# A gated block with routed experts: x loaded once, weights issued from another queue, each half batch routed alone

## The edit

Five things: x is loaded once, half by half, into `xall`, and serves both norm and residual; w1, w2 and b2 are issued by the sync queue behind x instead of by ScalarE; the unused tiles share one dummy region of 128 rows instead of seven, with the row of such a tile clamped in the table; all halves are routed alone (eight groups), with `row_gates` and `scatter` of a half one iteration earlier; and the buffers `wg` and `th` are gone, their results being written over `sq`, and `junk` is half as large.

```diff
-GROUPS = [((u, u + 1), u + 3) for u in range(0, HALVES // 2, 2)] + [((u,), u + 2) for u in range(HALVES // 2, HALVES)]
+GROUPS = [((u,), u + 2) for u in range(HALVES)]
...
@@ sync
-            load_xa(0)
+            def load_x(u):
+                sp.dma_start(xall[:, H * u:H * u + H, :], half_x(u)).then_inc(ld_x[u], 16)
+
+            load_x(0)
             sp.dma_start(wmod[:, :], wmod_d).then_inc(S["ld_wmod"], 16)
-            load_xa(1)
-            load_xr(0)
-            load_xr(1)
+            for u in range(1, HALVES):
+                load_x(u)
+            sp.dma_start(w1[:, :].rearrange("p (e f) -> p e f", e=E), w1_d.rearrange("e d f -> d e f")).then_inc(S["ld_w1"], 16)
+            sp.dma_start(w2[:, :].rearrange("p (e c d) -> p e c d", e=E, c=FC),
+                         w2_d.rearrange("e (c p) d -> p e c d", p=P)).then_inc(S["ld_w2"], 16)
+            sp.dma_start(b2[:, :], b2_d.rearrange("e d -> (e d)").unsqueeze(0).to_broadcast([P, E * D])).then_inc(S["ld_b"], 16)
             sp.wait_ge(S["consts"], CONSTS)
-            sp.dma_start(rows_d[E * REGION:E * REGION + DUMMY * P, :].rearrange("(j p) c -> p j c", p=P),
-                         pad_row[:, :].unsqueeze(1).to_broadcast([P, DUMMY, ROW])).then_inc(S["dummy_out"], 16)
-            load_xa(2)
-            ...
+            sp.dma_start(rows_d[E * REGION:E * REGION + P, :], pad_row[:, :]).then_inc(S["dummy_out"], 16)
@@ gpsimd
             for m in range(-1, HALVES):
-                head = 3 if m + 1 < HALVES else H
-                run_at(m - 4, lambda u: scatter(u, range(0, head)))
-                if m == HALVES - 1:
-                    scatter(m - 3, range(H))
+                run_at(m - 3, lambda u: scatter(u, range(0, 3)))
                 run_at(m + 1, gated)
                 run_at(m + 1, norm_pow)
                 run_at(m - 1, shift2)
                 run_at(m + 2, shift1)
                 run_at(m, rstd2_of)
-                run_at(m - 4, lambda u: scatter(u, range(head, H)))
+                run_at(m - 3, lambda u: scatter(u, range(3, H)))
                 run_at(m + 3, rstd1_of)
@@ scalar
             def square(u):
                 act.wait_ge(S["h1_d"], u + 1)
-                wait_for(act, S["wg_d"], u - 1)
+                wait_for(act, S["out2_d"], u - 1)
                 act.activation(half(sq, u), half(h1, u), ACT.Square).then_inc(S["sq_d"], 1)
             def tanh(u):
                 ...
-                act.activation(half(th, u), half(wg, u), ACT.Tanh, scale=GELU_C * GELU_A).then_inc(S["th_d"], 1)
+                act.activation(half(sq, u), half(sq, u), ACT.Tanh, scale=GELU_C * GELU_A).then_inc(S["th_d"], 1)
             def norms(u):
                 ...
+                wait_for(act, S["ss_d"], u)
...
-            act.dma_start(w1[:, :]...); act.dma_start(w2[:, :]...); act.dma_start(b2[:, :]...)
             for m in range(-1, HALVES):
-                if m == HALVES - 1:
-                    row_gates(m - 3)
+                run_at(m - 3, row_gates)
                 ...
-                if m % 2 == 0:
-                    run_at(m - 3, row_gates)
                 router_at(m, router_exp)
-                if m % 2 == 1 and m < HALVES - 1:
-                    run_at(m - 3, row_gates)
@@ vector
-                dve.wait_ge(ld_xr[u % 2], 16 * (u // 2) + 16)
...
-                tab(dve.scalar_tensor_tensor(tile_row[:, WINDOW:], ek[:, :], float(REGION), rk2[:, :], ALU.mult, ALU.add))
-                tab(dve.tensor_scalar(tile_exp[:, WINDOW:], ek[:, :], float(E - 1), None, ALU.min))
+                tab(dve.scalar_tensor_tensor(rkr[:, :], ek[:, :], float(REGION), rk2[:, :], ALU.mult, ALU.add))
+                dve.tensor_scalar(tile_exp[:, WINDOW:], ek[:, :], float(E - 1), None, ALU.min)
+                tab(dve.tensor_scalar(tile_row[:, WINDOW:], rkr[:, :], float(E * REGION), None, ALU.min))
@@ tensor
-                if g == 2:
+                if g == HALVES // 2:
                     pe.wait_ge(S["cnt0_ok"], 1)
...
-                    pe.wait_ge(S["pl_d"], 2)
-                    pe.wait_ge(S["hots_d"], 2)
+                    pe.wait_ge(S["pl_d"], HALVES // 2)
+                    pe.wait_ge(S["hots_d"], HALVES // 2)
```

More of the change, by code:

```diff
@@ L43 @@
 REGION = TOKENS + P
-DUMMY = TILES - TOKENS // P
 H2, X1, GG, TOK = 0, D, 2 * D, 3 * D
@@ L77, in sem @@
             return ctx.enter_context(nc.semaphore(name))
-        rows_d = nc.dram_tensor("expert_rows", [E * REGION + DUMMY * P, ROW], f32, kind="Internal").ap()
+        rows_d = nc.dram_tensor("expert_rows", [E * REGION + P, ROW], f32, kind="Internal").ap()
         out_rows = out_d.rearrange("b t d -> (b t) d")
@@ L117, in build @@
         gmag = sb("gmag", [B, 2, D])
-        xa = sb("xa", [P, NT, D])
-        xr = sb("xr", [P, NT, D])
+        xall = sb("xall", [P, B * NT, D])
         st1 = sb("st1", [P, NT, 6])
@@ L130, in build @@
         sq = sb("sq", [P, NT, D])
-        wg = sb("wg", [P, NT, D])
-        th = sb("th", [P, NT, D])
         out2 = sb("out2", [P, NT, D])
         og = sb("og", [P, NT, D])
-        junk = sb("junk", [P, NT, D])
+        junk = sb("junk", [P, H, D])
         ss = sb("ss", [P, NT])
@@ L200, in build @@
         pad_at = sb("pad_at", [1, E], i32)
+        rkr = sb("rkr", [1, LATE])
         tb = [sb(f"tb{s}", [P, ROW]) for s in range(SLOTS)]
@@ L235, in build @@
         S = {n: sem(n) for n in names}
-        ld_xa = [sem(f"ld_xa{i}") for i in range(2)]
-        ld_xr = [sem(f"ld_xr{i}") for i in range(2)]
+        ld_x = [sem(f"ld_x{u}") for u in range(HALVES)]
         rows_out = [sem(f"rows_out{i}") for i in range(RING)]
@@ L291, in window @@
                 table[0:1, bass.ds(i * WINDOW, WINDOW)]
-            top = E - 1 if table is tile_exp else E * REGION + (DUMMY - 1) * P
+            top = E - 1 if table is tile_exp else E * REGION
             _, values = nc.values_load_multi_w_load_instructions(
@@ L323, in _ @@
             sp.dma_start(c4[:, :], c_d).then_inc(S["ld_c"], 16)
[L325 to L333, removed]
-            load_xa(0)
-            sp.dma_start(wmod[:, :], wmod_d).then_inc(S["ld_wmod"], 16)
-            load_xa(1)
-            load_xr(0)
-            load_xr(1)
-            sp.wait_ge(S["consts"], CONSTS)
-            sp.dma_start(rows_d[E * REGION:E * REGION + DUMMY * P, :].rearrange("(j p) c -> p j c", p=P),
-                         pad_row[:, :].unsqueeze(1).to_broadcast([P, DUMMY, ROW])).then_inc(S["dummy_out"], 16)
-            load_xa(2)
[L344 to L348, removed]
+            def load_x(u):
+                sp.dma_start(xall[:, H * u:H * u + H, :], half_x(u)).then_inc(ld_x[u], 16)
+            load_x(0)
+            sp.dma_start(wmod[:, :], wmod_d).then_inc(S["ld_wmod"], 16)
+            for u in range(1, HALVES):
[4 more added lines that the diff above has]
+            sp.dma_start(b2[:, :], b2_d.rearrange("e d -> (e d)").unsqueeze(0).to_broadcast([P, E * D])).then_inc(S["ld_b"], 16)
+            sp.wait_ge(S["consts"], CONSTS)
+            sp.dma_start(rows_d[E * REGION:E * REGION + P, :], pad_row[:, :]).then_inc(S["dummy_out"], 16)
             def load(i, slot, at):
@@ L552, in normed1 @@
                 wait_for(act, S["hm1_d"], u - 1)
-                normed(u, lambda t: xa[:, H * (u % 2) + t, :], xn1, rstd1, nbias1, S["xn1_d"])
+                normed(u, lambda t: xall[:, H * u + t, :], xn1, rstd1, nbias1, S["xn1_d"])
             def normed2(u):
@@ L580, in norms @@
                 wait_for(act, S["ssc_d"], u - 1)
+                wait_for(act, S["ss_d"], u)
                 for t in range(H):
                     at = H * (u % 2) + t
-                    ins = act.activation(junk[:, at, :], out2[:, at, :], ACT.Square, accum_out=ss[:, at:at + 1])
+                    ins = act.activation(junk[:, t, :], out2[:, at, :], ACT.Square, accum_out=ss[:, at:at + 1])
                 ins.then_inc(S["ss_d"], 1)
@@ L730, in stats1 @@
             def stats1(u):
-                dve.wait_ge(ld_xa[u % 2], 16 * (u // 2) + 16)
+                dve.wait_ge(ld_x[u], 16)
                 wait_for(dve, S["pw1"], u - 1)
-                stats(u, lambda t: xa[:, H * (u % 2) + t, :], st1, mv1, var1, S["bn1"], S["mv1_d"], S["var1_d"], S["nb1"])
+                stats(u, lambda t: xall[:, H * u + t, :], st1, mv1, var1, S["bn1"], S["mv1_d"], S["var1_d"], S["nb1"])
             def bias1(u):
@@ L749, in gelu_in @@
                 dve.wait_ge(S["sq_d"], u + 1)
-                wait_for(dve, S["th_d"], u - 1)
-                dve.scalar_tensor_tensor(half(wg, u), half(sq, u), 1.0 / GELU_A, half(h1, u), ALU.add, ALU.mult)\
+                dve.scalar_tensor_tensor(half(sq, u), half(sq, u), 1.0 / GELU_A, half(h1, u), ALU.add, ALU.mult)\
                    .then_inc(S["wg_d"], 1)
@@ L757, in gelu_out @@
                 wait_for(dve, S["on_d"], u - 1)
-                dve.scalar_tensor_tensor(half(out2, u), half(th, u), 1.0, half(h1, u), ALU.add, ALU.mult)\
```

(3 more changed lines are left out.)

## The computation

```python
mod = (silu(c) @ wmod).reshape(4, 6, 1, 128)            # sa, ca, ga, sb, cb, gb; |ga|, |gb| at least 0.25
h = layernorm(x) * (1 + ca) + sa
out = gelu(h); on = out / norm(out)
ema_sim = on @ ema
seq_sim = max over s < t of on[t] . on[s]               # first row: ema_sim
gate = 1 - alpha + alpha * exp(-tau * (w * seq_sim + (1 - w) * ema_sim))
x = x + ga * out * gate
h = layernorm(x) * (1 + cb) + sb
logits = h @ router_W + router_b
e = argmax(logits)                                      # top-1
x = x + gb * softmax(logits)[e] * (relu(h @ W1[e] + b1[e]) @ W2[e] + b2[e])
```

## Baseline

| | us |
|---|---|
| three runs | 253.42, 254.26, 256.72 |
| span of the profiled execution, first to last instruction | 250.5 |
| TensorE busy (share of span) | 188.2 (75%) |
| VectorE busy | 177.1 (71%) |
| ScalarE busy | 137.1 (55%) |
| GpSimd busy | 137.5 (55%) |
| mean granted TensorE clock | 0.900 |
| DMA: bytes moved | 28.72 MB |

### Profiler output for the unedited kernel

The page is one execution under the profiler, slowest core; times in us unless marked ns, Lnnn a source line. Parts: engine busy times, 40 slices in busy tenths (PEclk is TensorE's granted clock), DMA queues, the critical chain, the costliest instruction groups (busy, mean ns, idle before and its releaser), DMA issues.

```text
span 250.5 us, 4660 instructions
## 1 busy us (share of the span) xinstructions
PE 188.2 (75%) x1113; PEld 139.2 (56%) x1114; DVE 177.1 (71%) x610; ACT 137.1 (55%) x386; POOL 137.5 (55%) x155
## 2 busy tenths in 40 slices
PE   1790469869898498989775345989989898989940
PEld 0140244435456254556444334878989898989930
DVE  3640336998899969798999374987878787878750
ACT  2320848576767586857482182266656565656610
POOL 8330433565747489886847757735363535353540
PEclk9999999995999959965999575599999999999995
DMA  5979711111202021221104913694343435353200
GB/s 151 304 242 330 225 43 43 42 43 44 78 7 82 4 97 42 104 66 63 66 32 150 294 54 128 235 306 138 122 132 113 136 99 143 110 153 97 65 2 0
DMA packets 22729, 28.72 MB, mean 115 GB/s; under 512 B 3210, under 2 KB 18352, under 8 KB 22712
## 3 DMA queue, kind: packets, MB, share of 16 engines
q1 hardware_dynamic: 16280, 15.32, 20.6%
q0 software_dynamic: 3296, 8.46, 9.4%
q10 hardware_dynamic: 3136, 4.75, 6.2%
HBM read 17.08 MB, written 11.89 MB: 116 GB/s over the span
## 4 chain that ended last, share of the span: by engine, by line
PE 36%; DVE 18%; ACT 13%; POOL 12%; issue 11%; ACTq 5%; DMA 2%; POOLq 1%; DVEq 0%; SPq 0%
PE banks L1193 13%; PE banks L1185 13%; ACT xn L547 5%; ACTq L657 4%; POOL expert_rows L484 4%; PE banks L1134 4%; ACT junk L583 3%; DVE rows L793 3%; POOL rstd L442 2%; PE banks L1178 2%; POOL h L458 2%; DVE mx L773 2%; POOL rows L462 2%; DMA wmod<-in_L_wmod 2%; ACT mods L564 1%
## 5 line engine op out<-in xcount | busy, mean ns | idle before, releaser
L521 POOL DMA_INDIRECT out_x<-ob,tok x39 | 38.3, 982 | 42.8 <-DVE ob L924 41.0
L1134 PE MATMUL banks<-onT 128*128 128x512 f32 (+3 forms) x96 | 44.8, 602 | 5.8 <-DVE mx L773 3.8
L1185 PE MATMUL banks<-h2s,w1s 128*128 128x128 f32 x312 | 44.2, 288 | 0.0
L1193 PE MATMUL banks<-w,hid 128*128 x312 | 42.5, 280 | 1.9 <-ACT hid L644 1.9
L484 POOL DMA_INDIRECT expert_rows<-rows,pos x32 | 33.7, 1052 | 13.7 <-issue 7.9
L644 ACT ACTIVATE hid<-hidb 128x512 f32<-128x512 f32 x39 | 24.6, 630 | 30.3 <-DVE hidb L912 30.2
L1185 PEld LDWEIGHTS banks<-h2s,w1s 128*128 128x128 f32 x312 | 40.4, 202 | 0.3
L1193 PEld LDWEIGHTS banks<-w,hid 128*128 128x128 f32 x312 | 38.7, 195 | 2.4 <-issue 2.3
L912 DVE TENSOR_TENSOR hidb<-banks,b 128x512 f32<-128x512 f32 x39 | 26.9, 691 | 8.1 <-PE banks L1185 6.4
L1134 PEld LDWEIGHTS banks<-onT 128*128 128x128 f32 x96 | 18.7, 227 | 20.3 <-issue 11.0
L773 DVE TENSOR_REDUCE mx<-banks 128x1 f32<-128x128 f32 (+7 forms) x32 | 24.0, 751 | 6.3 <-PE banks L1136 5.9
(11 more groups left out here) (173 smaller groups left out, 332.5 us busy)
## 6 DMA issues: line engine op xcount, KB each, us to landing
tb<-expert_rows SPq DMA_DIRECT2D x39, 194.0 KB, 2.4
xa<-in_L_attn_x SPq DMA_DIRECT2D x8, 256.0 KB, 2.7
xr<-in_L_attn_x SPq DMA_DIRECT2D x8, 256.0 KB, 2.7
w<-in_L_ffn_W ACTq DMA_DIRECT2D x1, 2048.0 KB, 9.2
expert_rows<-pad_row SPq DMA_DIRECT2D x8, 194.0 KB, 3.9
expert_rows<-pad_row SPq DMA_DIRECT2D x1, 1358.0 KB, 7.1
out_x<-ob,tok POOLq DMA_INDIRECT x39, 2.3
b<-in_L_ffn_b ACTq DMA_DIRECT2D x1, 512.0 KB, 16.1
```

The lines of the kernel that those rows point to most:

```text
L521: pool.indirect_dma_start(out_rows, bass.IndirectOffsetOnAxis(ap=tok[slot][:, :], axis=0), ob[slot][:, :], None, bounds_check=last_row, oo ...
L1134: ins = pe.matmul(p_sim[t % 2][:, c:c + w], mine, onT[:, c:c + w], start=True, stop=not last)
L1185: ins = pe.matmul(p_hid[slot % 2][:, c * P:(c + 1) * P], w1s[slot % 2][:, c * P:(c + 1) * P], h2s[slot % 2][:, :], start=True, stop=True)
L1193: ins = pe.matmul(p_y[slot % 2], hid[slot % 2][:, c * P:(c + 1) * P], w2[:, bass.ds(expert(2) * (FC * D) + c * D, D)], start=(c == 0), sto ...
```

## Measured

Run time went down by 3.1%.

The changed kernel takes 245.69 us (median of four runs, 244.75 to 247.66) against 254.74 us for the kernel before, measured with it: a ratio of 0.9694, 95% interval 0.9641 to 0.9746. The profiled spans are 243.8 and 250.5 us.

What follows compares the result with a forecast made beforehand. The prediction took VectorE as nearly full in the eight iterations and TensorE as setting the pace in the expert tiles. It summed 254.3 - 10.5 + 4.6 - 4 = 244.4 us and predicted 244.5 us, range 237 to 251.

Steps and rivals of the forecast that it cites:

- First step: Prologue: with weight and bias issues off ScalarE, the first half's tanh waits only for its own input; 10.5 us off.
- The allowance for other limits: Prologue: 10.5 us credited of the 11.17 us issue time, allowing for small loads sharing DMA engines with more traffic.
- Second step: Early-half iterations: routing halves alone costs VectorE 4 x 3.3 us instead of 2 x 4.3; plus 4.6 us.
- Nearly all on the path: Iterations: nearly all the added 4.6 us of routing lengthens the kernel, as VectorE has little idle time there.
- Third step: Last iteration: four of GpSimd's scatters move an iteration up, 5 us off there; 4 us counted in all.
- the smaller dummy write and the kept x count as nothing: Whole kernel: these two parts of the change were given no effect on the time.
- The way to "not faster": Scatter delays in five iterations, 6 us routing, 4 us prologue given back: 253 us; within 2% 0.13, slower by over 2% 0.04.

## Afterwards

### Why the prediction was right

The measured 245.69 us lies 1.2 us above the 244.5 us that was forecast, and inside the range of 237 to 251.

**Main cause.** ScalarE no longer issues the expert weights and bias. Before, its third bulk issue, the bias, held it for 11.17 us while the tanh of the first half waited; from 16.6 to 26.0 us VectorE, ScalarE and GpSimd computed nothing. With these three issues put back on ScalarE in the changed kernel it took 255.26 us, 0.7% more than the kernel before; with nothing but these three issues moved, the kernel before fell by 4.25% to 243.05 us. The other parts together bring nothing and cost about 1%.

**First step, the prologue: 10.5 us off. Right in kind, 1.4 us too large.** The first tanh came 9.10 us earlier (26.02 to 16.92), and that lead was whole at the fourth half. The allowance for other limits was too small: once ScalarE was free, the tanh waited 2.02 us for its own input from VectorE. This could be read ahead of time from VectorE's timeline of the kernel before:

```profile
15.89 0.69 DVE L751 SCALAR_TENSOR_TENSOR wg<-sq,h 128x512 f32<-128x512 f32 x1
```

This is the product that the tanh reads. It was through at 16.58 us, 9.44 us ahead of the 26.02 us at which the tanh started, so no more than that was to be had. A stall is worth its length less the time until the next thing would have been ready.

**Second step, routing each half alone: 4.6 us on. The iterations grew by 5.1 us, but not by the cost that was counted; that the two are near is luck.** The step said that the two longest operations of a group would halve with half the elements, so that a single group costs VectorE 3.3 us, where a double one costs 4.3. In three of the four early groups they did not: they take 0.82 and 1.20 us on 32 elements, where 64 took 0.79 and 1.19 (in the other, 1.03 and 0.19). These are not their own durations. VectorE and GpSimd of the kernel after, 57.6 to 61.4 us, the lines of the other engines left out:

```profile
57.61 1.94 POOL L447 TENSOR_TENSOR rows<-hm,mods 128x512 f32<-128x512 f32 x1
57.74 0.69 DVE L719 TENSOR_TENSOR hm<-xn,mods 128x512 f32<-128x512 f32 x1
...
58.56 0.19 DVE L794 TENSOR_REDUCE lmax<-lg 128x4 f32<-128x32 f32 x1
58.78 0.82 DVE L796 TENSOR_TENSOR lz<-lg,lmax 128x32 f32<-128x32 f32 x1
59.51 1.26 POOL L443 TENSOR_TENSOR h<-hm,mods 128x512 f32<-128x512 f32 x1
59.63 1.20 DVE L799 SCALAR_TENSOR_TENSOR cand<-lz,exp_less 128x32 f32<-128x32 f32 x1
60.86 0.19 DVE L802 TENSOR_REDUCE cmin<-cand 128x4 f32<-128x32 f32 x1
```

`lz` ends at 59.60 us, when GpSimd's first operation ends (59.55), and `cand` ends at 60.83, when its second does (60.77). The reduction `lmax`, with one input, takes 0.19 us in the middle of GpSimd's first operation. At 121 us, with GpSimd idle, the same two operations on the same shapes are as short:

```profile
121.39 0.19 DVE L796 TENSOR_TENSOR lz<-lg,lmax 128x32 f32<-128x32 f32 x1
121.61 0.19 DVE L799 SCALAR_TENSOR_TENSOR cand<-lz,exp_less 128x32 f32<-128x32 f32 x1
```

The Trainium skill, page "SBUF — State Buffer", section "SBUF: two separate sides", says that VectorE and GpSimd share a port pair as an exclusive lock, that a VectorE operation with two inputs in SBUF needs it against a GpSimd operation that reads SBUF, and that whoever starts first blocks the other for its whole instruction. The rows here agree: 0.19 us free, 0.82 and 1.20 us behind GpSimd. It also goes the other way: `hm`, with two inputs, takes its usual 0.69 us, and it is the GpSimd operation beside it that takes 1.94 us where it takes 1.26 us elsewhere.

So the step was mis-sized per group: counted in the same way, three single groups held VectorE about 4.1 us each and one 3.4 us, and two more groups should have cost near 7 us (an estimate). They cost less, because GpSimd also holds VectorE up in the iterations without a group. There it was the small `var`, with one input. VectorE of the kernel before, in such an iteration, held up and free:

```profile
68.79 1.15 DVE L728 TENSOR_SCALAR var<-mv 128x4 f32<-128x4 f32 x1
...
71.16 0.17 DVE L728 TENSOR_SCALAR var<-mv 128x4 f32<-128x4 f32 x1
```

In the kernel after every `var` of these iterations takes 0.17 us, as `lz` and `cand` now stand where GpSimd's operations fall. From the second to the eighth half VectorE's busy time grew from 69.99 to 74.27 us, by 4.3 us: near the 4.6 us of the sum, by errors that cancel.

Nor were these 4.3 us the whole of the growth. TensorE's clock made up much of it. The fourth half's iteration grew most, from 12.57 to 16.71 us, at a granted clock of 0.80 where it stood at 0.98. The first eight of its sixteen similarity matmuls, kernel after:

```profile
61.49 2.48 PE L1107 MATMUL banks<-onT 128*128 128x512 f32 x4
...
63.87 2.88 PE L1107 MATMUL banks<-onT 128*128 128x512 f32 x4
```

In the kernel before these took 1.32 and 1.51 us. The clock was 0.50 (the lower of TensorE's two levels) from 61.49 to 66.64 us, and 1.00 over the same matmuls before. The sixteen took 9.48 us for 6.49, and the chain of waits of the kernel after goes through them, so up to 3.0 of the 5.1 us are the clock's (an estimate). With halves 0+1 and 2+3 routed together again this iteration still took 14.01 us, at 0.88. "Nearly all on the path" is not shown either: in a kernel with every half routed alone and the scatters where they were, VectorE was busy 4.1 us more than with the old grouping (73.96 for 69.85) and the iterations 3.2 us longer, with the clock at 0.78 for 0.89 mixed in.

**Third step, scatters out of the last iteration: 4 us off. The stretch named lost 4.04 us, and 1.5 us came back right behind it.** The last iteration up to the shift of the seventh half went from 20.33 to 16.29 us. The next stretch went from 8.73 to 10.24 us. GpSimd there, kernel before and then after:

```profile
141.95 1.04 POOL L442 TENSOR_TENSOR rstd<-var,minus_half 128x4 f32<-128x4 f32 x1
146.84 1.04 POOL L484 DMA_INDIRECT expert_rows<-rows,pos  x1 [3.86 <-DVE pos L859]
```

```profile
137.57 1.04 POOL L427 TENSOR_TENSOR rstd<-var,minus_half 128x4 f32<-128x4 f32 x1 [3.64 <-DVE var L702]
```

Before, VectorE made the variance of the eighth half (`var`) while the scatters ran. With the scatters gone it came to stand behind the shift: VectorE is busy 8.28 us in this stretch, where it was 3.88, and GpSimd waits 3.64 us for it. That is about as long as it waited before for the rows' positions (3.86 us), but one scatter more now follows: the last of the fifth half stood ahead of the shift before, and stands behind it now. So five scatters left the last iteration, four of them for an earlier one. The net is 2.5 us in the profile. With the scatters put back one iteration later the kernel took 246.88 us (ratio 0.9717 for 0.9694), which timing alone can't tell from nothing. The step read the length of one engine's queue and didn't ask who would be last once it was shorter.

**The sum.** Terms of -10.5, +4.6 and -4 gave -9.9 us; the profile shows -9.1, +5.1 and -2.5, together -6.5 us in spans that differ by 6.7. The medians differ by 9.1 us. The rest of 2.4 us lies in which execution was profiled. In every run that has both, the time is 1.7 to 1.9 us above the span (245.52 and 243.8 in the kernel after), so the profiled execution of the kernel before took about 252.2 us (an estimate), 2.5 us under its median, and that of the kernel after, at 245.52 us, is near its median. Which stages make up these 2.5 us in a usual execution is not shown, and that the total came within 1.2 us of the forecast is in part luck. That the smaller dummy write and the kept x count as nothing was not tried apart, but the moved issues alone, without them, did at least as well.

The way to "not faster" that was given was added up wrongly. Its terms, scatters that delay five iterations by 2 us each, 6 us of routing and 4 us of the prologue given back, with the other steps as forecast, give 259.8 us and not 253. By the traces the iterations as a whole grew by 5.1 us and the prologue gave back 1.4.

### What to carry to other kernels

A long DMA issue in the chain belongs on the queue of an engine that has nothing to compute, or behind the last thing that is urgent there; look at what stands ahead of it in the same queue rather than at its own size. Credit only the time until the next input would have been ready. Where a short VectorE operation looks long in a profile, hold its end against GpSimd's timeline before scaling it with its size, and ask what else would be held up in its place.

### What was not expected of the hardware

- The third of three bulk issues pays for those ahead. Behind 4 MB of weights in its own queue an issue took 11.17 us (bias, ScalarE), 11.34 us (bias, sync) and 12.36 us (a small write, sync); with no weights ahead in its queue the bias issue took 0.34 us. On ScalarE the weights themselves were issued in 0.39 and 0.84 us. The Trainium skill, page "DMA: Bandwidth & Descriptors", section "SWDGE vs HWDGE vs iDMA", under "Issuing engines are not separate DMA queues", says that issuing from several engines saves only the sequencer's issue time, usually small beside the transfer. Here the bias issue took 11.17 of the 16.1 us from issue to landing, and taking it off ScalarE was the gain.
- Seven loads of x in a row took 7.34 us to issue, about 1.05 us each, where single ones took 0.37 to 0.43 us in the kernel before.
- Starting the same iterations 9 us earlier changed the clock granted to them, in two kernels with the old grouping: from 0.98 to 0.88 in the fourth half's. That iteration grew by 1.4 and 1.7 us, and its first four similarity matmuls took 2.47 us in both where they had taken 1.32. What decides the clock was not tried.
- A VectorE operation with a single input, `var` on 128x4, took 1.15 us and ended with GpSimd's operation (69.94 and 69.90 us); free it takes 0.17 us.
